# Two-block windowed-attention and spectral-filter network: one layer's units on four array tiles, two stages re-ordered

## Chip, cores and metric

The kernel runs on one core of one Trainium2 chip. The metric is device time in microseconds (us) of one execution; lower is better. The engines are PE (TensorE), DVE (VectorE), ACT (ScalarE), POOL (GpSimd) and SP (which issues most DMAs). All arithmetic of the parts that change is f32.

## The reference, cut to what matters

The input `x` has 8 images of 112 x 112 positions and 48 channels. Four residual layers follow each other.

```python
x = x + window_attention(layernorm(x))        # shifted 7x7 windows, 3 heads of 32, then a gate per image
x = x + quantized_ffn_A(layernorm(x))         # 48 -> 192 -> 48 in rounded formats
x = x + conv(layernorm(x))                    # below
x = x + quantized_ffn_B(layernorm(x))

def conv(x):
    xu = upsample_by_2_with_fft(x)            # 224 x 224
    h = xu @ W1.T + b1                        # 48 -> 192 hidden units
    h = coef[:,0] + coef[:,1]*h + coef[:,2]*(h*h)
    h = h @ W2.T + b2                         # 192 -> 48
    return lowpass_with_fft(h)[:, ::2, ::2]   # back to 112 x 112
```

## The kernel before, in words

The engines run hand-written instruction streams that meet at semaphores; each engine executes its own stream strictly in the order in which the code writes it. One semaphore starts at 1, so a wait for `n + 2` means that item `n` is done.

Each image passes four stages: *attention*, *fine*, *down*, *turn*. They are software-pipelined: while `fine` computes the convolution of image i, the same loop carries FFN A of image i + 1 (stream SA) and FFN B of image i - 1 (stream SB) as small jobs between the steps. The first image has only SA beside it, the last only SB.

**Attention** (`attend`, 16 strips per image). Per strip PE runs, in this order: `scores(n)`, `tokens(n+1)` (transposes of the next strip's inputs), `probs(n-1)` (12 transposes of the previous strip's probabilities), `queries_keys(n+1)`, `outputs(n-1)`, `project(n-2)`, `values(n+1)`. ACT empties PSUM in the order tokens, probs, exponential, queries, keys, outputs, values. DVE adds the bias (L830), takes maxima (L837), subtracts (L839), sums (L843) and normalizes (L847).

**Fine** (`body`, `step`; 56 steps of 4 fine rows per image, four steps with s = 0..3 to a body). In step n PE runs: `step_b(n+1)`, jobs of SA, `step_a(n+2)` (upsampling), `step_t(n-1)` (transposes), `step_c(n)`, `step_d(n-1)` (lowpass), then jobs of SA and SB. `step_b` is the first layer (W1) on the tile `us`: its partitions 0-48 hold one half of the rows of the step with the bias row, 64-112 the other half (s = 0, 1), 448 columns each. Units 0-127 of the two halves are two matmuls of 49 contraction rows (L1575, into banks 1 and 3). Units 128-191 of both are one full-array matmul with a block weight matrix (L1577, into bank 2). ACT squares the results (`squares`: two instructions into `hs`, L1268, then two of 64 partitions into `he`, L1271 and L1273). The linear term reaches the second layer by a copy of `us` into the free halves of `he`: DVE copies one (`step_uc`, L934), ACT the other (`linear`, 49 x 448). `step_c` is the second layer, accumulated in bank 4: two matmuls from `hs` (L1586) and two from `he` (L1589), each pair on the two column halves of the array. ACT's `step_g` copies bank 4 to `gs`. `squares` of step n+1 is issued before `step_g(n)`, and ACT runs copies for the FFN streams ahead of and behind it.

**Down** (12 groups of 4 channels): `down_t` transposes the odd samples (4 transposes, L1712), ACT copies them to `zT`, `down_f` applies the lowpass (L1720) and adds half of the even samples by four more matmuls with `half_s` (L1722) into the same accumulation. DVE adds the result to the image (`xr <- xi + ps`, L1138, channel-strided). POOL does nothing here.

**Turn** upsamples the next image along the other axis, and POOL centers the image after that.

```python
def step_c(n, par):
    p.wait_ge(ma["gs"], n + 1)
    p.wait_ge(ma["uc"], n + 2)
    p.wait_ge(ma["ul"], n + 2)
    p.wait_ge(ma["hs"], 4 * n + 3)     # the squares of step n
```

Of the kernel before, what the change touches and what calls it, by code (L numbers as in the profile page):

```python
# [16 lines left out]
ALU = mybir.AluOpType  # L17
# [13 lines left out]
def build(nc, ins, out):  # L31
# [21 lines left out]
    with ctx:  # L53
# [42 lines left out]
        half_s = sb("half_s", [W, W])  # L96
# [87 lines left out]
        he = sb("he", [128, 2, 2, PW])  # L184
# [32 lines left out]
        ta = phase("ta", "t zt f x")  # L217
# [16 lines left out]
        def _(sp):  # L234
# [16 lines left out]
            for g in range(LT):  # L251
                load(0, g)
            loads = [(ident[:, :], ins["ident"]), (ones[:, :], ins["ones"]),
                     (upT[:, :], ins["upT"]), (dnT[:, :], ins["dnT"]), (half_s[:, :], ins["half"]), (wqkv[:, :], ins["wqkv"]),
# [44 lines left out]
        NLD = 16 * (17 + 8)  # L299
# [406 lines left out]
        def _(g):  # L706
            for buf in (posb[:, :], pr[:, :, :], xT[:, :, :], qs[:, :, :], ysl[:, :, :], he[:, :, :, :]):
                nc.gpsimd.memset(buf, 0.0).then_inc(s_cm, 1)
# [69 lines left out]

            stats(0)
# [3 lines left out]
            fine(0, 1, None)  # L783
            stats(2)
            with g.Fori(1, B - 2) as i:
                attention(i + 1)
                fine(i, i + 1, i - 1)
                stats(i + 2)
            attention(B - 1)
            fine(B - 2, B - 1, B - 3)  # L790
            fine(B - 1, None, B - 2)
            g.wait_ge(ta["x"], B * NG + 1)
# [5 lines left out]
        def _(v):  # L798
# [225 lines left out]
            def body(i, j, b, c, prev=True, nxt=True):  # L1024
# [7 lines left out]
                for s in range(4):  # L1032
# [33 lines left out]
                    if s == 2:  # L1066
                        if j is not None:
                            job_relu(v, SA, na, 1)
                        if b is not None:
                            job_relu(v, SB, nb, 0)  # L1070
# [61 lines left out]
            def down(i, j, b):  # L1132
                tail_1(j, b)
                if b is not None:
                    v.wait_ge(fb["x"], b * FT + FT + 1)
                for k in range(NG):
                    v.wait_ge(ta["f"], i * NG + k + 2)
                    nc.vector.tensor_tensor(xr[:, :, k * CG:(k + 1) * CG].rearrange("p a b -> p b a"),  # L1138
                                            xi[:, bass.ds((i & 1) * W, W), k * CG:(k + 1) * CG].rearrange("p a b -> p b a"),
# [34 lines left out]
        def _(a):  # L1174
# [90 lines left out]
            def squares(n, par):  # L1265
                for k in (0, 2):
                    a.wait_ge(ma["b"], 3 * n + k // 2 + 2)
                    nc.scalar.activation(hs[:, par, k // 2, :], ps[:, 1 + k, 0:PW], ACT.Square)\  # L1268
# [5 lines left out]
                    .then_inc(ma["hs"], 1)  # L1274
# [6 lines left out]
            def linear(n, par, first=False):  # L1281
# [3 lines left out]
                copy(he[PAD:PAD + C1, par, 1, :], us[PAD:PAD + C1, :]).then_inc(ma["ul"], 1)  # L1285
# [40 lines left out]
            def body(i, j, b, c, prev=True, nxt=True):  # L1326
# [6 lines left out]
                for s in range(4):  # L1333
# [8 lines left out]
                    if s == 2:  # L1342
                        if j is not None:
                            job_evac_h(a, SA, na, 2)
# [14 lines left out]
                    if s == 2 and ks:  # L1359
                        job_std(a, rn, ks)  # L1360
# [35 lines left out]
            def down(i, j):  # L1396
                for k in range(NG):
# [3 lines left out]
                    copy(zT[:, k % 2, :], ps[0:H, 2 * (k % 2), 0:CG * W]).then_inc(ta["zt"], 1)  # L1401
                    if j is not None and k == 1:
# [34 lines left out]
        def _(p):  # L1437
# [98 lines left out]
            def gates(i, conv):  # L1536
                if conv is not None:
                    step_b(conv * UT_)
# [18 lines left out]
                if conv is not None:  # L1557
                    step_b(conv * UT_ + 1)
# [11 lines left out]
            def step_b(n):  # L1570
                p.wait_ge(ma["us"], n + 2)
                p.wait_ge(ma["hs"], 4 * n + 1)
                for s in range(2):
                    rows = slice(PAD * s, PAD * s + C1)
                    mm(ps[:, 1 + 2 * s, 0:PW], c_w1[rows, 2 * s, :], us[rows, :], start=True, stop=True)\  # L1575
# [3 lines left out]
            def step_c(n, par):  # L1579

                p.wait_ge(ma["gs"], n + 1)
                p.wait_ge(ma["uc"], n + 2)
# [5 lines left out]
                for s in range(2):  # L1588
                    i = mm(ps[PAD * s:PAD * s + PAD, 4, 0:PW], c_w2q[:, 1 + s, :], he[:, par, s, :], start=False, stop=True)  # L1589
# [20 lines left out]
            def step(n, par, first=False, left=2, middle=nothing, before_a=nothing, before_t=nothing, end=nothing):  # L1610

                if left > 0:
                    step_b(n + 1)
# [7 lines left out]
                step_c(n, par)  # L1621
# [70 lines left out]
            def fine(i, j, b):  # L1692
                if i is not None:
                    n0 = i * UT_
                    if j is None:
                        step_a(n0)
                        step_b(n0)
# [10 lines left out]
            def down_t(i, k):  # L1708
                if k > 1:
                    p.wait_ge(ta["zt"], i * NG + k)  # L1710
                for c in range(CG):
                    x = nc.tensor.transpose(ps[0:H, 2 * (k % 2), c * W:(c + 1) * W], zdn[:, H:2 * H, k * CG + c],  # L1712
                                            ident[0:W, 0:W])
                x.then_inc(ta["t"], 1)

            def down_f(i, k):
# [3 lines left out]
                mm(ps[0:H, 4 + k % 2, 0:CG * W], dnT[:, :], zT[:, k % 2, :], start=True, stop=False)  # L1720
                for c in range(CG):
# [182 lines left out]
```

## Time and profile before

| what | value |
|---|---|
| median of 3 runs | 5008.59 us (5007.98 to 5015.29) |
| the profiled execution's own time | 5013.64 us |
| span of its trace, first to last instruction | 5011.8 us |
| PE busy, share of the span | 4486.3 us, 90% |
| DVE busy | 3569.7 us, 71% |
| ACT busy | 3187.7 us, 64% |
| POOL busy | 613.9 us, 12% |

Busy shares are averages over stages with different limits, and a busy PE is not a PE at its peak. The span and the profiled execution's time differ by 1.8 us of start and end; the median lies 5.05 us below that execution. An f32 matmul appears as two instructions (two passes) in the trace, a transpose as one.

### The profile page before, as it was taken

How to read it: one execution, taken by the hardware profiler on the slowest of the kernel's cores; microseconds unless marked ns; L12 is line 12 of the kernel's file. 1: busy time of each engine (PE TensorE's matmuls, PEld its weight loads, DVE VectorE, ACT ScalarE, POOL GpSimd, SP SyncE). 2: the span in 40 equal slices, each digit the busy share in tenths (PEclk: the TensorE clock that was granted, in tenths of full speed). 3: DMA queues.
4: the chain of work that ended last, by engine and by line, in shares of the span. 5: the costliest groups of instructions: out<-in, count | busy, mean ns of one | idle time of the engine just before them, and what ended most of it. 6: DMA issues, size and time to landing. Idle time of an engine off the chain costs nothing.

```text
span 5011.8 us, 146116 instructions
## 1 busy us (share of the span) xinstructions
PE 4486.3 (90%) x51384; PEld 2841.0 (57%) x51384; DVE 3569.7 (71%) x6691; ACT 3187.7 (64%) x5870; POOL 613.9 (12%) x928
## 2 busy tenths in 40 slices
PE   3836899898998999988999889998899899999997
PEld 2715655675556745476555765566555675556554
DVE  4777766686776867767776777768677686774555
ACT  3635667576774767756775567756677476774764
POOL 4101100110001100011000200002000110100103
PEclk9856999988998989988999889998899898999996
DMA  2000000000000000000000000010000000000000
GB/s 55 1 0 2 0 0 0 20 1 4 7 7 24 1 5 7 7 23 1 6 7 7 21 1 7 7 25 2 2 7 7 24 1 5 7 7 4 8 7 22
DMA packets 29299, 43.62 MB, mean 9 GB/s; under 512 B 10760, under 2 KB 24904, under 8 KB 29064
## 3 DMA queue, kind: packets, MB, share of 16 engines
q1 hardware_dynamic: 24752, 40.37, 3.2%
q8 instruction: 158, 2.59, 0.2%
q10 hardware_dynamic: 2744, 0.01, 0.0%
q14 instruction: 77, 0.63, 0.0%
q0 software_dynamic: 1568, 0.03, 0.0%
HBM read 21.10 MB, written 19.27 MB: 8 GB/s over the span
## 4 chain that ended last, share of the span: by engine, by line
PE 68%; DVE 17%; issue 8%; ACT 3%; DVEq 1%; POOL 1%; ACTq 1%; DMA 1%; POOLq 0%; SPq 0%
PE ps L1575 9%; PE ps L1577 9%; PE ps L1566 7%; PE ps L1586 7%; PE ps L1589 6%; PE ps L1605 4%; PE ps L1598 3%; PE ps L1482 3%; DVE scratch L839 3%; DVE mx L837 3%; PE ps L1722 3%; DVE scratch L830 3%; PE ps L1470 2%; PE ps L665 2%; PE ps L1720 2%
## 5 line engine op out<-in xcount | busy, mean ns | idle before, releaser
L927 DVE COPY us<-ps 128x448 f32<-128x448 f32 x448 | 279.9, 625 | 477.0 <-PE ps L1566 465.0
L1176 ACT ACTIVATE gs<-ps 128x448 f32<-128x448 f32 x448 | 244.0, 545 | 581.8 <-PE ps L1589 575.4
L1268 ACT ACTIVATE hs<-ps 128x448 f32<-128x448 f32 x896 | 440.2, 548 | 85.7 <-PE ps L1575 81.1
L1575 PE MATMUL ps<-us,c_w 49*128 49x448 f32 x1792 | 471.7, 604 | 9.1 <-DVE us L927 8.2
L1566 PE MATMUL ps<-upT_s,ysl 112*128 112x224 f32 x1792 | 443.1, 371 | 30.9 <-POOL ysl L752 28.5
L1577 PE MATMUL ps<-us,c_w 128*128 128x448 f32 x896 | 470.0, 607 | 0.0
L1176 ACT ACTIVATE scratch<-ps 128x512 f32<-128x512 f32 (+3 forms) x512 | 399.7, 808 | 68.9 <-PE ps L1495 56.0
L1586 PE MATMUL ps<-hs,c_w2q 128*64 128x448 f32 x1792 | 441.1, 571 | 0.0
L752 POOL COPY ysl<-arena 112x192 f32 (+1 forms) x448 | 156.2, 349 | 2266.2 <-PE ps L1566 2188.6
L1589 PE MATMUL ps<-he,c_w2q 128*64 128x448 f32 x1792 | 417.6, 545 | 0.0
L1566 PEld LDWEIGHTS ps<-upT_s,ysl 112*128 112x128 f32 x1792 | 333.9, 196 | 114.6 <-issue 82.8
L636 ACT ACTIVATE scratch<-ps 128x448 f16<-128x448 f32 x630 | 321.3, 541 | 32.7 <-PE ps L665 20.9
L1577 PEld LDWEIGHTS ps<-us,c_w 128*128 128x128 f32 x896 | 136.4, 192 | 301.9 <-issue 301.9
L1605 PEld LDWEIGHTS ps<-gT,dnT_s 112*112 112x112 f32 x896 | 121.4, 174 | 317.2 <-DVE gT L939 296.1
L1598 PE MATMUL ps<-ident_s,gs 128*112 128x128 f32 x1792 | 270.4, 273 | 7.0 <-ACT scratch L636 7.0
L1176 ACT ACTIVATE xT<-ps 48x392 f32<-48x392 f32 x256 | 134.4, 525 | 210.6 <-PE ps L1447 209.1
L939 DVE COPY gT<-ps 112x384 f32<-112x384 f32 x448 | 245.7, 548 | 29.8 <-PE ps L1598 29.8
L1176 ACT ACTIVATE he<-us 49x448 f32<-49x448 f32 x448 | 257.6, 575 | 13.4 <-DVE us L927 2.6
L1605 PE MATMUL ps<-gT,dnT_s 112*112 112x192 f32 x896 | 259.5, 372 | 5.2 <-DVE gT L939 5.2
L843 DVE TENSOR_REDUCE ls<-pr 128x24 f32<-128x1176 f32 x128 | 176.4, 1378 | 120.7 <-ACT pr L1213 120.7
L1271 ACT ACTIVATE he<-ps 64x448 f32<-64x448 f32 x448 | 242.1, 540 | 19.9 <-PE ps L1577 9.1
L1495 PE MATMUL ps<-ident_s,pr 128*128 128x128 f32 x1536 | 225.5, 305 | 29.4 <-DVE pr L847 29.3
(177 smaller groups left out, 9487.0 us busy)
## 6 DMA issues: line engine op xcount, KB each, us to landing
out<-ostage SPq DMA_DIRECT2D x91, 144.0 KB
xi<-in_x SPq DMA_DIRECT2D x24, 504.0 KB
xi<-in_x SPq DMA_DIRECT2D x8, 450.0 KB
out<-ostage SPq DMA_DIRECT2D x91, 19.5 KB
xi<-in_x SPq DMA_DIRECT2D x24, 68.2 KB
out<-xb SPq DMA_DIRECT2D x3, 504.0 KB
out<-ostage SPq DMA_DIRECT2D x91, 4.5 KB
arena<-in_pos ACTq DMA_DIRECT2D x49, 0.2 KB
```

Of the source, the lines that this page charges most:

```text
L636: nc.scalar.activation(S["h16"][:, k, :], ps[:, banks[1][k], 0:PAIRS * H], ACT.Copy).then_inc(L["h16"], 1)
L927: nc.vector.tensor_copy(us[:, :], ps[:, 0, 0:PW]).then_inc(ma["us"], 1)
L939: nc.vector.tensor_copy(gT[:, :].rearrange("p (r c) -> p r c", c=C), ps[0:W, 5, :].rearrange("p (r c) -> p r c", c=PAD)[:, :, 0:C]).then_i ...
L1176: return nc.scalar.activation(dst, src, ACT.Copy)
L1268: nc.scalar.activation(hs[:, par, k // 2, :], ps[:, 1 + k, 0:PW], ACT.Square)\
L1566: i = mm(ps[:, 0, x * W2:(x + 1) * W2], ysl[:, 2 * x:2 * x + 2, :].rearrange("p a b -> p (a b)"), upT[:, :], start=True, stop=True)
L1575: mm(ps[:, 1 + 2 * s, 0:PW], c_w1[rows, 2 * s, :], us[rows, :], start=True, stop=True)\
L1577: mm(ps[:, 2, 0:PW], c_w1[:, 1, :], us[:, :], start=True, stop=True).then_inc(ma["b"], 1)
L1586: mm(ps[PAD * s:PAD * s + PAD, 4, 0:PW], c_w2q[:, 0, :], hs[:, par, s, :], start=True, stop=False)
L1589: i = mm(ps[PAD * s:PAD * s + PAD, 4, 0:PW], c_w2q[:, 1 + s, :], he[:, par, s, :], start=False, stop=True)
L1598: i = nc.tensor.transpose(ps[0:W, 5, o:o + 128], gs[:, x * W2 + half * W:x * W2 + (half + 1) * W], ident[:, :])
L1605: mm(ps[0:W, 6, 0:RW], dnT[:, :], gT[:, RW:2 * RW], start=True, stop=True).then_inc(ma["d"], 1)
```

## The change

Three edits.

1. `step_b` computes units 128-191 by four matmuls on 64 x 64 quarters of the array (s picks the rows and the bank, x the half of the columns of `us`), 224 columns each, into banks 3 and 4 instead of bank 2. Bank 4 is also the bank of `step_c`. So the four matmuls wait for `step_g` of the step before last (except where marked `early`), and `step_c(n)` waits for all four `squares` of step n+1. `he` gets a new layout; the copies of `us` become two of 224 columns each on DVE and on ACT; the second matmul pair of `step_c` becomes four of 224 columns. On ACT, SA's third copy of a body moves from ahead of the squares of s = 2 to behind them; DVE swaps two `job_relu`.
2. In `down` the even samples are transposed too (4 more transposes), ACT copies them with a factor 0.5 into `hs`, POOL adds them to the image (`xr <- xi + hs`, channel-strided, 112 x 448), and DVE adds the lowpass result (`xr <- xr + ps`). The four `half_s` matmuls go, with their constant and its DMA.
3. In `attend`, PE runs `probs(n-1)` right behind `scores(n)`, and `outputs(n-1)` ahead of `queries_keys(n+1)`; ACT empties probs ahead of tokens.

```diff
@@ POOL @@
+            def down(i, b):
+                if b is not None:
+                    g.wait_ge(fb["x"], b * FT + FT + 1)
+                for k in range(NG):
+                    g.wait_ge(ta["ze"], i * NG + k + 2)
...
+                    nc.gpsimd.tensor_tensor(xr[:, :, k * CG:(k + 1) * CG].rearrange("p a b -> p b a"),
+                                            xi[:, bass.ds((i & 1) * W, W), k * CG:(k + 1) * CG].rearrange("p a b -> p b a"),
+                                            hs[0:H, 0, k % 2, :].rearrange("p (b a) -> p b a", b=CG), ALU.add)\
+                        .then_inc(ta["xe"], 1)
@@ DVE @@
-                nc.vector.tensor_copy(he[0:C1, par, 0, :], us[0:C1, :]).then_inc(ma["uc"], 1)
+                for s in range(2):
+                    i = nc.vector.tensor_copy(he[0:C1, par, 1, s, :], us[PAD * s:PAD * s + C1, W2:2 * W2])
+                i.then_inc(ma["uc"], 1)
...
+                    v.wait_ge(ta["xe"], i * NG + k + 2)
                     v.wait_ge(ta["f"], i * NG + k + 2)
@@ ACT @@
+                if not first:
+                    probs(n - 1)
                 if not last:
                     tokens(n + 1)
-                if not first:
-                    probs(n - 1)
...
-                nc.scalar.activation(he[PAD:128, par, 0, :], ps[PAD:128, 2, 0:PW], ACT.Square)\
-                    .then_inc(ma["hs"], 1)
-                nc.scalar.activation(he[0:PAD, par, 1, :], ps[0:PAD, 2, 0:PW], ACT.Square)\
-                    .then_inc(ma["hs"], 1)
+                for x in range(2):
+                    r = slice(PAD * x, PAD * x + PAD)
+                    nc.scalar.activation(he[r, par, x, :, :], ps[r, 3:5, 0:W2], ACT.Square).then_inc(ma["hs"], 1)
...
-                copy(he[PAD:PAD + C1, par, 1, :], us[PAD:PAD + C1, :]).then_inc(ma["ul"], 1)
+                for s in range(2):
+                    i = copy(he[PAD:PAD + C1, par, 0, s, :], us[PAD * s:PAD * s + C1, 0:W2])
+                i.then_inc(ma["ul"], 1)
...
+                    a.wait_ge(ta["te"], i * NG + k + 2)
+                    if k > 1:
+                        a.wait_ge(ta["xe"], i * NG + k)
+                    nc.scalar.activation(hs[0:H, 0, k % 2, :], ps[0:H, 2 * (k % 2) + 1, 0:CG * W], ACT.Copy, scale=0.5)\
+                        .then_inc(ta["ze"], 1)
@@ PE @@
                 scores(n)
+                if not first:
+                    probs(n - 1, early=second or third)
                 if not last:
                     tokens(n + 1)
                 if not first:
-                    probs(n - 1, early=second or third)
+                    outputs(n - 1, 1 - par)
                 if not last:
                     queries_keys(n + 1)
-                if not first:
-                    outputs(n - 1, 1 - par)
...
-                mm(ps[:, 2, 0:PW], c_w1[:, 1, :], us[:, :], start=True, stop=True).then_inc(ma["b"], 1)
+                if not early:
+                    p.wait_ge(ma["gs"], n)
+                    p.sem_inc(s_apart, 1)
+                for s, x in ((0, 0), (1, 1), (0, 1), (1, 0)):
+                    rows, to = slice(PAD * s, PAD * s + C1), slice(PAD * x, PAD * x + PAD)
+                    i = mm(ps[to, 3 + s, 0:W2], c_w1[rows, 1, to], us[rows, x * W2:(x + 1) * W2], start=True, stop=True)
+                i.then_inc(ma["b"], 1)
...
+                if after:
+                    p.wait_ge(ma["hs"], 4 * n + 9)
...
-                for s in range(2):
-                    i = mm(ps[PAD * s:PAD * s + PAD, 4, 0:PW], c_w2q[:, 1 + s, :], he[:, par, s, :], start=False, stop=True)
+                for x in range(2):
+                    for s in range(2):
+                        i = mm(ps[PAD * s:PAD * s + PAD, 4, x * W2:(x + 1) * W2], c_w2q[:, 2 - x, :], he[:, par, x, s, :],
+                               start=False, stop=(x == 1))
...
+                for o, done, free in ((1, "t", "zt"), (0, "te", "ze")):
+                    if k > 1:
+                        p.wait_ge(ta[free], i * NG + k)
+                    for c in range(CG):
+                        x = nc.tensor.transpose(ps[0:H, 2 * (k % 2) + 1 - o, c * W:(c + 1) * W],
+                                                zdn[:, o * H:(o + 1) * H, k * CG + c], ident[0:W, 0:W])
+                    x.then_inc(ta[done], 1)
...
-                mm(ps[0:H, 4 + k % 2, 0:CG * W], dnT[:, :], zT[:, k % 2, :], start=True, stop=False)
-                for c in range(CG):
-                    x = mm(ps[0:H, 4 + k % 2, c * W:(c + 1) * W], zdn[:, 0:H, k * CG + c], half_s[:, :],
-                           start=False, stop=(c == CG - 1))
-                x.then_inc(ta["f"], 1)
+                mm(ps[0:H, 4 + k % 2, 0:CG * W], dnT[:, :], zT[:, k % 2, :], start=True, stop=True).then_inc(ta["f"], 1)
```

## Rows read from the trace of the kernel before

**Rows 1.** Chain that ended last inside one image's fine stage (2382 to 2727): shares.

```profile
by line: PE ps L1575 15.1%; PE ps L1577 14.9%; PE ps L1566 12.3%; PE ps L1586 11.2%; PE ps L1589 9.6%; PE ps L1605 6.2%; PE ps L1598 5.5%; issue 5.3%; PE ps L665 3.5%; PE ps L679 2.9%; PE ps L683 2.7%; PE ps L668 2.4%; DVE scratch L602 2.1%
```

**Rows 2.** Timeline, one body of fine, PE and ACT: start us, us, engine, what.

```profile
2550.08 1.02 PE L1575 MATMUL ps<-us,c_w 49*128 49x448 f32 x4
...
2553.85 0.97 PE L1586 MATMUL ps<-hs,c_w2q 128*64 128x448 f32 x4
...
2557.14 1.02 PE L1575 MATMUL ps<-us,c_w 49*128 49x448 f32 x4
...
2558.10 1.02 PE L1577 MATMUL ps<-us,c_w 128*128 128x448 f32 x2
2558.19 0.98 ACT L1268 ACTIVATE hs<-ps 128x448 f32<-128x448 f32 x2 [0.52 <-PE ps L1575]
...
2558.95 0.36 PE L652 MATMUL ps<-identb,scratch 112*96 112x112 bf16 x4
...
2559.76 0.54 ACT L1273 ACTIVATE he<-ps 64x448 f32<-64x448 f32 x1
...
2560.50 0.97 PE L1586 MATMUL ps<-hs,c_w2q 128*64 128x448 f32 x4
...
2562.84 0.58 ACT L1176 ACTIVATE he<-us 49x448 f32<-49x448 f32 x1
...
2564.31 0.97 ACT L1268 ACTIVATE hs<-ps 128x448 f32<-128x448 f32 x2
...
2566.35 0.97 PE L1586 MATMUL ps<-hs,c_w2q 128*64 128x448 f32 x4
...
2572.40 0.97 PE L1586 MATMUL ps<-hs,c_w2q 128*64 128x448 f32 x4
...
2574.88 0.65 PE L1575 MATMUL ps<-us,c_w 49*128 49x448 f32 x2
```

**Rows 3.** Timeline, one attention strip: ACT's copy of the queries, then PE's values.

```profile
2263.47 0.82 ACT L1195 ACTIVATE qs<-ps 96x784 f32<-96x784 f32 x1
...
2264.43 0.89 PE L1470 MATMUL ps<-wqkv_s,xT 48*64 48x96 f32 x32 [0.40 <-ACT qs L1195]
```

**Rows 4.** Groups by shape on ACT: line, shapes, count | busy us, mean ns | idle.

```profile
L555 ACT ACTIVATE st<-st 112x24 f32<-112x24 f32 x72 | 16.1, 224 | 1.8
```

**Rows 5.** Timeline, one group of the down stage and the start of the next.

```profile
2735.26 0.56 PE L1712 MATMUL ps<-ident_s,arena 112*112 112x112 f32 x4
...
2735.58 0.98 DVE L1138 TENSOR_TENSOR xr<-xi,ps 112x448 f32<-112x448 f32 x1 [1.49 <-PE ps L1722]
2735.65 0.92 PE L1720 MATMUL ps<-zT,dnT_s 112*112 112x448 f32 x2
2735.85 0.55 ACT L1176 ACTIVATE zT<-ps 112x448 f32<-112x448 f32 x1 [2.03 <-PE ps L1712]
...
2736.40 1.60 PE L1722 MATMUL ps<-half_s,arena 112*112 112x112 f32 x8
...
2737.84 0.56 PE L1712 MATMUL ps<-ident_s,arena 112*112 112x112 f32 x4
```

**Rows 6.** Groups by shape on POOL.

```profile
L746 POOL TENSOR_TENSOR xs<-xa,ln_r 112x336 f32<-112x336 f32 x128 | 96.3, 753 | 840.5 <-PE ps L1447 838.3 <-POOL xa L741 2.2
...
L432 POOL TENSOR_TENSOR xb<-xr,arena 112x384 f16 x9 | 18.5, 2052 | 4.5 <-DVE arena L426 4.5
```

**Rows 7.** Instructions of L830, one image; then full clock: duration min/median/max, first and last start.

```profile
L830 DVE TENSOR_TENSOR scratch<-ps,bias_s x16: 1372/1383/1384, 2201.6 to 2342.6; 128x1176 f32<-128x1176 f32 x16
...
L830 DVE TENSOR_TENSOR scratch<-ps,bias_s x3: 1373/1373/1374, 2258.1 to 2276.0; 128x1176 f32<-128x1176 f32 x3
```

**Rows 8.** Two stretches of attention: length, busy PE, PEld, DVE, ACT, POOL, PEclk, DMA.

```profile
2333.80:2336.00 2.20, 2.20 (x12) 2.20 (x11) 2.13 (x3) 1.35 (x3) 0.00 (x0) 0.50 0.00 0
2336.00:2339.50 3.50, 3.50 (x114) 2.35 (x113) 2.56 (x3) 3.50 (x5) 0.00 (x0) 0.99 0.00 0
```

**Rows 9.** Timeline of PE in the first of these stretches.

```profile
2333.75 2.60 PE L1495 MATMUL ps<-ident_s,pr 128*128 128x128 f32 x12
```

More of the change, by code:

```diff
@@ L253, in _ @@
             loads = [(ident[:, :], ins["ident"]), (ones[:, :], ins["ones"]),
-                     (upT[:, :], ins["upT"]), (dnT[:, :], ins["dnT"]), (half_s[:, :], ins["half"]), (wqkv[:, :], ins["wqkv"]),
+                     (upT[:, :], ins["upT"]), (dnT[:, :], ins["dnT"]), (wqkv[:, :], ins["wqkv"]),
                      (wout[:, :], ins["wout"]), (bout[:, :], ins["bout"].partition_broadcast(H)),
@@ L706, in _ @@
         def _(g):
[L707 removed]
+            for buf in (posb[:, :], pr[:, :, :], xT[:, :, :], qs[:, :, :], ysl[:, :, :], he[:, :, :, :, :]):
                 nc.gpsimd.memset(buf, 0.0).then_inc(s_cm, 1)
@@ L783, in _ @@
             fine(0, 1, None)
+            down(0, None)
             stats(2)
@@ L787, in _ @@
                 fine(i, i + 1, i - 1)
+                down(i, i - 1)
                 stats(i + 2)
@@ L790, in _ @@
             fine(B - 2, B - 1, B - 3)
+            down(B - 2, B - 3)
             fine(B - 1, None, B - 2)
+            down(B - 1, B - 2)
             g.wait_ge(ta["x"], B * NG + 1)
@@ L1066, in body @@
                     if s == 2:
+                        if b is not None:
+                            job_relu(v, SB, nb, 0)
                         if j is not None:
                             job_relu(v, SA, na, 1)
-                        if b is not None:
-                            job_relu(v, SB, nb, 0)
                     if s == 3:
@@ L1358, in body @@
                             job_square(a, rn, ks, nb + 1 if b is not None and nxt else None)
-                    if s == 2 and ks:
-                        job_std(a, rn, ks)
+                    if s == 2:
+                        if j is not None:
+                            job_evac_h(a, SA, na, 2)
+                        if ks:
+                            job_std(a, rn, ks)
                     if s == 3 and j is not None:
@@ L1537, in gates @@
                 if conv is not None:
-                    step_b(conv * UT_)
+                    step_b(conv * UT_, early=True)
                 p.wait_ge(ga["csum"], i + 2)
@@ L1557, in gates @@
                 if conv is not None:
-                    step_b(conv * UT_ + 1)
+                    step_b(conv * UT_ + 1, early=True)
                 p.wait_ge(ga["gbc"], i + 2)
@@ L1568, in step_a, with step_b @@
                 i.then_inc(ma["a"], 1)
-            def step_b(n):
+            def step_b(n, early=False):
                 p.wait_ge(ma["us"], n + 2)
@@ L1574, in step_b, with step_c @@
                     rows = slice(PAD * s, PAD * s + C1)
-                    mm(ps[:, 1 + 2 * s, 0:PW], c_w1[rows, 2 * s, :], us[rows, :], start=True, stop=True)\
+                    mm(ps[:, 1 + s, 0:PW], c_w1[rows, 2 * s, :], us[rows, :], start=True, stop=True)\
                         .then_inc(ma["b"], 1)
-                mm(ps[:, 2, 0:PW], c_w1[:, 1, :], us[:, :], start=True, stop=True).then_inc(ma["b"], 1)
-            def step_c(n, par):
+                if not early:
[5 more added lines that the diff above has]
+                i.then_inc(ma["b"], 1)
+            def step_c(n, par, after=True):
                 p.wait_ge(ma["gs"], n + 1)
+                if after:
+                    p.wait_ge(ma["hs"], 4 * n + 9)
                 p.wait_ge(ma["uc"], n + 2)
@@ L1612, in step @@
                 if left > 0:
-                    step_b(n + 1)
+                    step_b(n + 1, early=first)
                 middle()
@@ L1620, in step @@
                     step_t(n - 1)
-                step_c(n, par)
+                step_c(n, par, after=left > 0)
                 if not first:
@@ L1696, in fine @@
                         step_a(n0)
-                        step_b(n0)
+                        step_b(n0, early=True)
                         step_a(n0 + 1)
```

36 lines of the change are left out of this document (14 added, 22 removed).

## The prediction, made before the change was run

> **What bounds the kernel now.** I read the page first (PE is busy 90% of the span, more than any other engine), then each stage by itself, since a stage has its own limit. In fine, the longest stage, the chain that ended last is PE nearly throughout: its lines carry about 85%, and "issue" 5% [rows 1]. So the timeline of one body comes next [rows 2]. The reader is to see four rounds of step_b (L1575), step_c (L1586) and the next step_b, 24.80 us from the first L1575 to the one of the next body. From step_c to step_c the four intervals are 6.65, 5.85 and 6.05 us, and 6.25 back to the next body's first (24.80 less the others). ACT works beside PE and finishes the squares just ahead of step_c: those begun at 2558.19 end at 2560.30, step_c starts at 2560.50. That costs nothing yet, because step_c(n) needs the squares of step n, which are a whole step old.
>
> In down, one group takes 2.58 us of PE (2735.26 to 2737.84): 0.39 transposes, 0.75 lowpass, 1.44 the eight half_s passes [rows 5]. DVE waits 1.49 us per group for L1722 and ACT 2.03 for the transposes, so PE is the bound.
>
> In attention at full clock, a strip takes 8.95 us, from one bias add to the next, and DVE is the limit: PE itself waits 0.40 us for the queries before `values` [rows 3, 7]. Over one whole image the strips average 9.40 us (141.0 us for 15 intervals) [rows 7]; the rest comes with stretches in which the granted clock is 0.5 [rows 8].
>
> **Edit 1, the four tiles.** On PE, step_b and what leads to the next instruction take 1.81 us (2557.14 to 2558.95) [rows 2]. L1577 starts 0.96 after L1575, of which 0.75 is two passes of 448 columns (as L1720 shows [rows 5]) and 0.21 a change of weights and array division. Four tiles side by side would need 0.375 for their two passes of 224 columns, and one more change of 0.21 to get back to the full array: 0.96 + 0.375 + 0.21 = 1.55. So PE saves about 0.25 us per step. That tiles of 64 x 64 do run side by side, `values` shows: its 32 passes of 96 columns take 0.89 us [rows 3], against 2.57 one after another at L1720's rate (0.75 us for 896 columns).
>
> The new waits decide what is left of it. The wait of the four tiles for step_g of the step before last costs nothing: step_g ends just before the linear copy starts (2562.84), and the tiles would come 0.96 after L1575, past 2564.0 [rows 2]. The other one is on the path: step_c(n) now waits for the squares of step n+1, issued in the same step. The squares start 1.05 after L1575 at the earliest (2558.19 less 2557.14) and last 2.11. The handover from ACT to PE takes 0.14 (2264.29 to 2264.43) [rows 3]. So step_c cannot start before L1575 + 3.30, while the distances now are 3.77 and 3.36 in the first two steps and less in the others: ACT's speed takes over from PE's.
>
> ACT also gets slower. Its linear copy ends 2.92 after step_c (2563.42 less 2560.50) and becomes two of 224 columns. A copy of 24 columns takes 0.224 [rows 4], one of 448 takes 0.58 [rows 2], so a line between them gives 0.39 each: 0.22 more with a gap of 0.02. The copy then ends at 3.14. From there, step_c to step_c:
> - into s = 1: two FFN copies first, 0.89 (2563.42 to 2564.31), then 2.11 + 0.14: 6.28, was 5.85.
> - into s = 2: again two, since the third moved behind the squares: 6.28, was 6.05.
> - into s = 3: PE still sets it, 2.48 to the next L1575, then 3.77 less 0.25: 6.00, was 6.25.
> - into s = 0: 3.29 less 0.04 that the FFN job waits less, then 3.30: 6.55, was 6.65.
>
> Together 25.11 against 24.80, or 0.31 lost per body. With 13.75 bodies per image and 8 images: **+34 us**. I cost the first and last image like the others; they carry one FFN stream each.
>
> Bounds: if two halves cost exactly what one copy costs, the two middle intervals shrink by 0.22 each and the body gains 0.13 (-14 us); if each half costs as much as the whole (0.58 and a gap), the body loses 1.28 (+141 us). I take the line, as both its ends are ACT copies within one partition set or less. DVE's copy also splits; it feeds step_c two steps later, and that distance hides what the second half adds; without it, it would cost a few tenths per step. The moved FFN copy runs while PE does step_c (1.7 us); DVE's swapped job_relu waits for it there and is needed only a step later. The second pair of step_c keeps its columns in all.
>
> **Edit 2, down.** PE's group becomes 0.39 + 0.39 + 0.75 = 1.53. ACT's two copies (0.55 each) and DVE's add (0.98) [rows 5] fit under that. The POOL add is in no row. Low end: 2.24 ns per element, as in its 336-element multiply: 1.00 us. High end: 5.34 ns, as in its slowest adds: 2.39 us [rows 6]. I take 1.7, nearer to the low end: DVE's channel-strided add costs 2.19 ns per element [rows 5] against 1.17 of its contiguous L830 (1.373 us for 1176) [rows 7], and the same stride on POOL would make 1.00 into some 1.5 to 1.9. So POOL sets the group at 1.7 and saves 0.88. Twelve groups give 10.6, less 1.5 for the longer way in and out (one more copy of 0.55 and an add of 0.98): 9.1 per image, **-73 us** in all; with the ends -89 (PE sets 1.53) and -6. POOL is moved past nothing but the wait for the last FFN add of SB; its centering of the next image but one comes later in turn, after the reloads. SP's reload still waits for DVE's last add. The constant's DMA at the start is 24 against 25 and lies under the rest of the loads: 0.
>
> **Edit 3, attention.** The DVE round of 8.95 has no instruction less, so at full clock nothing can be gained; the cover for the reorder is PE's 0.40 of waiting. Now `outputs` follows the transposes with only `tokens` between and waits for ACT's copies, perhaps 0.6, while the wait before `values` goes. I put 0 there, with +0.2 on some 110 strips as the bad end (+22). A gain is possible above 8.95: 0.45 on 15 strips of 8 images is 54 us, which went with the half clock. The new order leaves no wait of PE beside `project`. I take a quarter: **-15 us**, ends +22 and -54.
>
> **Sum.** 34 - 73 - 15 = -54, against the profiled execution's 5013.64, which is 4959.6. The median lies 5.05 lower, so I predict 4955 us.
>
> **Rivals.** *PE keeps its 0.25 in every step* (squares early enough): -112 instead of +34, 4809 us. Against it: step_c would have to start below L1575 + 3.30. *The round trip through ACT is dearer*: each half copy costs what the whole did, fine loses 141 and the time is 5062, slower than before. It decides against the change once a body loses more than 0.8 us, that is 88 us, what down and attention give. For it: a copy of 24 columns already takes 0.224 [rows 4]. *The POOL add is dear*: at 2.39 down gives back all but 6, and 34 - 6 - 15 makes 5022. The slowest POOL adds ran beside busy DVE work, which down has less of. *The tiles do not run side by side*, so the edit doesn't do what it says: 1.5 us instead of 0.375 on PE, 0.87 more than now per step, over 5300 us. `values` speaks against it.
>
> *Transposes do not hold the clock up*: down would be half transposes, and at the lower level its group would take 3.06 instead of 2.58, +46 in place of -73, so 5074 us. Against it: in a stretch of 2.2 us with nothing but transposes on PE [rows 9] the clock was granted at 0.5, and right behind it at 0.99 [rows 8], so it rose from 1.2 to 2.4 GHz out of transposes alone. The Trainium skill's page TensorE: Matmul & The Clock Gate (Part 4: PE-mode transpose) states that transposes do not count as busy in the way matmuls do. By that rule the first of these times would stand, by the rows the forecast; the trace disagrees with the page.
>
> **Chances.** Forecast 0.60, PE's full saving 0.08, dear round trip 0.14, dear POOL add 0.11, clock 0.04, tiles 0.03. A measurement of this kernel can tell about 0.2% (10 us) from no change. Faster by more than that: nearly all of the first, the second, and a little of the POOL case with attention's gain, 0.66; within it 0.08; slower 0.26. The range reaches from 4870 (fine at -14, the rest a little better than taken) to 5062 (the dear round trip); it leaves out PE's full saving, the clock and the tiles.
>
> **What would show it.** Fine: L1577 replaced by eight passes within about 0.4 us; step_c starting 0.14 behind the last square in three steps of four, with PE idle there waiting for ACT; body 25.1. Down: group 1.7, ended by POOL. Attention: 8.95 at full clock, fewer stretches at half clock. The prediction is wrong if PE does not wait for the squares, if the ACT halves are not near 0.39, or if the POOL add is far from 1.7.

## The result and the profile after

The changed kernel takes 4956.23 us (median of 4 runs, 4954.03 to 4957.81), the kernel before on the same chip 5011.94: a ratio of 0.9893, 95% interval [0.9877, 0.9908], some 54 us less. The forecast was 4955. The total is met; of its three terms, fine came as forecast, down gave less and attention gave more. The table sums stages of the profiled executions, one of each kernel; fine runs from VectorE's first write of its output to TensorE's first transposes of down, down from there to the first product of the turn, attention from its first transposes to the start of fine. Of down and attention the seven images are counted that have both ends; "end" is the last down with the last FFN behind it. The columns make up 56.3 of the 59.8 us; the rest lies in stages that are not listed.

| us | span | fine, 8 images | down, 7 | end | attention, 7 |
|---|---|---|---|---|---|
| before | 5011.8 | 2643.0 | 227.1 | 109.5 | 1384.1 |
| after | 4952.0 | 2682.1 | 192.0 | 95.5 | 1337.8 |
| difference | -59.8 | +39.1 | -35.1 | -14.0 | -46.3 |

**Fine.** The timeline of one body after, PE and ACT (start us, us, engine, what):

```profile
2647.80 0.97 PE L1615 MATMUL ps<-hs,c_w2q 128*64 128x448 f32 x4 [0.38 <-ACT he L1287]
...
2653.78 0.97 PE L1615 MATMUL ps<-hs,c_w2q 128*64 128x448 f32 x4
...
2657.02 1.02 PE L1596 MATMUL ps<-us,c_w 49*128 49x448 f32 x4
...
2657.97 0.61 PE L1603 MATMUL ps<-us,c_w 49*64 49x224 f32 x8
2658.07 0.98 ACT L1283 ACTIVATE hs<-ps 128x448 f32<-128x448 f32 x2 [0.47 <-PE ps L1596]
2658.51 0.40 PE L651 MATMUL ps<-identb,scratch 112*96 112x112 bf16 x4
...
2658.93 1.09 ACT L1287 ACTIVATE he<-ps 64x448 f32<-64x448 f32 x2
...
2660.35 0.97 PE L1615 MATMUL ps<-hs,c_w2q 128*64 128x448 f32 x4 [0.19 <-issue]
...
2666.65 0.97 PE L1615 MATMUL ps<-hs,c_w2q 128*64 128x448 f32 x4 [0.50 <-ACT he L1287]
...
2672.95 0.97 PE L1615 MATMUL ps<-hs,c_w2q 128*64 128x448 f32 x4 [0.38 <-ACT he L1287]
```

From step_c (L1615) to step_c this body shows 5.98, 6.57, 6.30 and 6.30 us, forecast 6.00, 6.55, 6.28 and 6.28; in [rows 2] it was 6.25, 6.65, 5.85 and 6.05. The tiles run side by side: the FFN product behind them starts 1.49 after L1596 (2658.51 less 2657.02), where it was 1.81, so TensorE does save 0.32. It then waits for the squares, which begin 1.05 after L1596 and end at 2660.02; step_c starts 0.33 behind them. TensorE's groups by line over some 12 bodies give the sum of that wait (line, shapes, count | busy us, mean ns | idle just before, and who ended it). The tiles (L1603), which wait for the copied result of the step before last, have no idle time in front of them:

```profile
L1615 PE MATMUL ps<-hs,c_w2q 128*64 128x448 f32 x192 | 46.7, 564 | 13.3 <-ACT he L1287 11.0 <-issue 2.2
...
L1603 PE MATMUL ps<-us,c_w 49*64 49x224 f32 x376 | 28.6, 375 | 0.0
```

ScalarE's halved copy, from its groups by shape in the same stretch:

```profile
L1191 ACT ACTIVATE he<-us 49x224 f32<-49x224 f32 x92 | 35.6, 387 | 1.7
```

**Attention.** One image's strips as a window of the kernel before (length; busy PE, PEld (weight loads), DVE, ACT, POOL; PEclk, the granted clock, where 1.00 is 2.4 GHz and 0.50 is 1.2; DMA):

```profile
1604.40:1745.90 141.50, 129.91 (x3834) 105.23 (x3832) 118.61 (x114) 100.80 (x174) 23.03 (x28) 0.90 0.00 1
```

The same image after:

```profile
1589.90:1724.90 135.00, 122.25 (x3834) 98.89 (x3832) 123.06 (x115) 99.78 (x174) 29.21 (x28) 0.95 0.00 1
```

At full clock a strip takes 8.95 as before [rows 7]; the half-clock stretches behind the first two strips are gone (behind them the granted clock is 1.00 from 1607.9 to 1724.9, and was 0.94 from 1624.4 to 1745.9 before). TensorE's waits in seven strips at full clock, after, are one per strip (us in total, times, longest):

```profile
PE ps L1529 <- ACT scratch L1191: 4.4, 7, 0.7
```

**Down.** The timeline of one stage after, GpSimd and VectorE:

```profile
2713.98 0.96 DVE L1153 TENSOR_TENSOR xr<-xr,ps 112x448 f32<-112x448 f32 x1 [0.57 <-PE ps L1752]
2713.99 1.37 POOL L784 TENSOR_TENSOR xr<-xi,hs 112x448 f32<-112x448 f32 x1 [0.21 <-ACT hs L1421]
...
2715.52 0.94 DVE L1153 TENSOR_TENSOR xr<-xr,ps 112x448 f32<-112x448 f32 x1 [0.57 <-PE ps L1752]
...
2717.07 1.37 POOL L784 TENSOR_TENSOR xr<-xi,hs 112x448 f32<-112x448 f32 x1 [0.17 <-issue]
2717.09 1.37 DVE L547 SCALAR_TENSOR_TENSOR st<-st,epst 112x8 f32<-112x8 f32 x1 [0.18 <-DVE st L543]
...
2719.87 6.68 POOL L784 TENSOR_TENSOR xr<-xi,hs 112x448 f32<-112x448 f32 x5 [1.43 <-ACT hs L1421]
...
2722.12 0.22 DVE L559 RECIPROCAL st<-st 112x8 f32<-112x8 f32 x1
...
2722.63 1.30 DVE L563 TENSOR_TENSOR st<-st 112x8 f32<-112x8 f32 x1
...
2723.96 1.29 DVE L565 SCALAR_TENSOR_TENSOR st<-st 112x8 f32<-112x8 f32 x1
...
2725.28 1.68 DVE L579 TENSOR_TENSOR xb<-scratch,st 112x384 f32<-112x384 f32 x1
2726.89 1.82 DVE L1153 TENSOR_TENSOR xr<-xr,ps 112x448 f32<-112x448 f32 x2
```

The GpSimd add takes 1.37, less than TensorE's group: the adds L1153 at the start follow each other at 1.54 (2713.98 to 2715.52), where a group took 2.58 [rows 5]. But VectorE's small FFN operations of 112 x 8, in a row from 2722.63 on, take 1.3 each, and L579 behind them 1.68. The next add of VectorE then comes at 2726.89, so TensorE, which needs the PSUM bank back, waits; its waits in this stage:

```profile
PE ps L1752 <- DVE xr L1153: 3.9, 2, 3.7
```

The windows of the end and of the steady part:

```profile
2724.30:2732.80 8.50, 4.78 (x16) 3.02 (x16) 5.82 (x6) 1.71 (x4) 3.39 (x3) 0.80 0.00 1
2712.00:2720.00 8.00, 7.81 (x51) 5.69 (x50) 6.24 (x7) 4.58 (x12) 5.61 (x5) 1.00 0.01 2
```

One hole of 3.7 us, and half clock behind it: a stage went from 32.6 to only 27.5. Half clock at the start of a stage (0.50 over its first 4.7 us) is not new: the kernel before had 0.58 there.

### The profile page after: what moved, and what is told of

The parts are those of the page before. It is cut to its first block, busy times and chain, and to the rows that moved or that the text cites. A ratio compares the mean times of both kernels' runs of the same rounds, so it can differ in the third digit from the quotient of the medians.

```text
span 4952.0 us, 156584 instructions
## 1 busy us (share of the span) xinstructions
PE 4270.5 (86%) x55480; PEld 2765.3 (56%) x55480; DVE 3713.7 (75%) x7139; ACT 3282.8 (66%) x6414; POOL 804.4 (16%) x1024
## 4 chain that ended last, share of the span: by engine, by line
PE 41%; DVE 23%; issue 16%; ACT 15%; ACTq 2%; DVEq 1%; POOL 1%; DMA 1%; POOLq 0%; SPq 0%
PE ps L1615 7%; PE ps L1619 6%; PE ps L1596 5%; ACT he L1287 5%; PE ps L1587 4%; DVE scratch L853 3%; DVE mx L851 3%; DVE scratch L844 3%; DVE ls L857 3%; ACT pr L1228 3%; ACT scratch L635 3%; PE ps L1636 2%; PE ps L1603 2%; PE ps L678 2%; ACT he L1191 2%
## 5 line engine op out<-in xcount | busy, mean ns | idle before, releaser
L1615 PE MATMUL ps<-hs,c_w2q 128*64 128x448 f32 x1792 | 442.7, 572 | 113.4 <-ACT he L1287 89.9
L1587 PE MATMUL ps<-upT_s,ysl 112*128 112x224 f32 x1792 | 467.5, 385 | 30.9 <-POOL ysl L751 28.5
L1287 ACT ACTIVATE he<-ps 64x448 f32<-64x448 f32 x896 | 481.7, 538 | 11.0
L1596 PE MATMUL ps<-us,c_w 49*128 49x448 f32 x1792 | 473.9, 606 | 6.4 <-DVE us L941 6.2
L1619 PE MATMUL ps<-he,c_w2q 128*64 128x224 f32 x3584 | 422.4, 356 | 0.0
L1619 PEld LDWEIGHTS ps<-he,c_w2q 128*64 128x64 f32 x3584 | 268.6, 139 | 247.0 <-issue 209.0
L949 DVE COPY he<-us 49x224 f32<-49x224 f32 x896 | 241.7, 270 | 201.5 <-PE ps L1619 193.8
L1587 PEld LDWEIGHTS ps<-upT_s,ysl 112*128 112x128 f32 x1792 | 316.4, 197 | 98.8 <-issue 64.9
L1191 ACT ACTIVATE he<-us 49x224 f32<-49x224 f32 x896 | 346.9, 387 | 18.6 <-DVE us L941 2.4
L1603 PE MATMUL ps<-us,c_w 49*64 49x224 f32 x3584 | 279.8, 383 | 0.0
L1603 PEld LDWEIGHTS ps<-us,c_w 49*64 49x64 f32 x3584 | 94.7, 133 | 303.5 <-issue 303.5
L1228 ACT ACTIVATE pr<-scratch 128x1176 f32<-128x1176 f32 x128 | 154.5, 1207 | 125.4 <-DVE scratch L853 125.2
```

The source lines that it names most:

```text
L1191: return nc.scalar.activation(dst, src, ACT.Copy)
L1228: nc.scalar.activation(pr[:, :, 0:TOK], sx[:, :, :, :].rearrange("p h j k -> p (h j) k"), ACT.Exp).then_inc(at["exp"], 1)
L1287: nc.scalar.activation(he[r, par, x, :, :], ps[r, 3:5, 0:W2], ACT.Square).then_inc(ma["hs"], 1)
L1587: i = mm(ps[:, 0, x * W2:(x + 1) * W2], ysl[:, 2 * x:2 * x + 2, :].rearrange("p a b -> p (a b)"), upT[:, :], start=True, stop=True)
L1596: mm(ps[:, 1 + s, 0:PW], c_w1[rows, 2 * s, :], us[rows, :], start=True, stop=True)\
L1603: i = mm(ps[to, 3 + s, 0:W2], c_w1[rows, 1, to], us[rows, x * W2:(x + 1) * W2], start=True, stop=True)
```

## The experiments

All times are medians; each ratio is to the kernel before on the same chip. Stages are sums over one profiled execution.

**The three edits, each alone, and the change without the first.** Each is the diff's own part on the kernel before: e_tiles the tiles with the split copies, the squares and the moved FFN copy, e_down the transposes with the GpSimd add, e_attn the order of TensorE and ScalarE in attention; e_no_tiles has the last two.

> The kernel before with edit 1 alone (four tiles, split copies, moved FFN copy). If the changed kernel's fine stage is read rightly (a stage of 343.9 us against 338.7), fine loses some 37 us and nothing else moves: about 37 us slower than before, body 25.1 us. Rival: the loss in fine came from its neighbours (the other two edits), and PE's 0.3 us per step is a gain by itself: up to 110 us faster, body below 24.0.

> The kernel before with edit 2 alone (even samples by transposes, added on GpSimd). Theory from the changed kernel's trace: PE sets a group at 1.53 us, but VectorE's small FFN operations and its adds are stretched beside the GpSimd adds and a hole of several us opens in the middle, so a down stage loses some 5 us and the time falls by about 41 us. The prediction's step: GpSimd sets the group at 1.7 us, 73 us faster. Rival: the hole belongs to fine's new order (edit 1), then alone it gives the whole 12 x 1.05 us per image, 89 us.

> The kernel before with edit 3 alone (probabilities right behind scores). Theory: it keeps the clock up, strips stay at 8.95 us through the image, 6 to 7 us per image: 47 to 57 us faster. The prediction's step: a quarter of that, 15 us faster. Rival: the gain in attention is there only because down ends differently (edit 2) and the clock enters attention high: then alone 0 to 10 us.

> The changed kernel without edit 1 (edits 2 and 3 on the kernel before). Theory: it loses nothing in fine (body 24.8), so it is some 37 us faster than the changed kernel, about 4919 us, and beats both. Rival: the edits are not additive (the tiles pay elsewhere, or fine's slack is used up), and it stands at the changed kernel's 4956 us or above.

| | us | ratio | fine | down, 7 | attention, 7 |
|---|---|---|---|---|---|
| e_tiles | 5047.78 | 1.0082 [1.0058, 1.0105] | 2684.9 | 229.3 | 1367.0 |
| e_down | 4942.10 | 0.9873 [0.9854, 0.9892] | 2642.3 | 188.6 | 1358.1 |
| e_attn | 4970.89 | 0.9928 [0.9908, 0.9948] | 2643.3 | 227.9 | 1341.5 |
| e_no_tiles | 4920.35 | 0.9829 [0.9810, 0.9848] | 2642.2 | 188.0 | 1345.6 |

Edit 1 by itself costs 0.8% (41 us of 5011, interval 29 to 53), and fine is 41.9 longer; the rival of a gain falls. Edit 2 by itself gives 64 us (54 to 73), more than the 41 expected, edit 3 36 us (26 to 46), less than the 47 to 57 expected. Down is about as long with edit 2 alone as in the changed kernel, so the hole is not edit 1's doing. Edits 2 and 3 together give 86 us (76 to 95), not 100, a difference at the edge of what these intervals can tell. That part of the gain can be had only once, as both shorten attention (by 26.0 and 42.6 alone, 38.5 together), is not shown: e_tiles leaves attention as it was and still has 17.1 less of it, so one execution's attention moves by that much. The kernel without edit 1 is faster than the changed one, as expected.

**The two halves of edit 3.** Both on the kernel before. In e_probs_only the transposes of the probabilities go ahead (and ScalarE's copy of them ahead of its copy of the tokens), in e_outputs_only the product with the values:

```diff
 e_probs_only
-                if not last:
-                    tokens(n + 1)
                 if not first:
                     probs(n - 1, early=second or third)
                 if not last:
+                    tokens(n + 1)
                     queries_keys(n + 1)
...
 e_outputs_only
                     probs(n - 1, early=second or third)
+                    outputs(n - 1, 1 - par)
                 if not last:
                     queries_keys(n + 1)
-                if not first:
-                    outputs(n - 1, 1 - par)
```

> The kernel before with the first half of edit 3: TensorE makes the transposes of the probabilities right behind the scores and ScalarE copies them first, but outputs stays behind the queries and keys, next to project. Theory A (what counts is that outputs and project no longer stand together, so TensorE's pauses are spread): the stretches at half clock stay, the strips of an image stay near 141 us and the gain is under 15 us. Theory B (what counts is that the probabilities are made early): the strips fall to 136 us and the time by 36 us, as with the whole edit.

> The kernel before with the second half of edit 3: outputs ahead of the queries and keys, the transposes of the probabilities stay behind tokens. Theory A: the strips fall to 136 us and the time by some 36 us. Theory B: the strips stay near 141 us and the gain is under 15 us; it may even lose, since outputs then waits for ScalarE's copies right behind the transposes, up to 0.6 us per strip, 60 us.

The first takes 5105.57 us (1.0167 [1.0133, 1.0201]), the second 5199.48 us (1.0384 [1.0347, 1.0420]). Both theories fall. Each half alone makes TensorE pause at full clock for one copy of ScalarE's that now comes second. Its waits in two strips of e_probs_only (us in total, times, longest):

```profile
PE ps L1454 <- ACT xT L1176: 2.9, 2, 1.5
```

The fourth image's strips there, as a window (its eight images take 150.6 to 168.9 us):

```profile
1642.20:1811.00 168.80, 145.49 (x3836) 120.15 (x3835) 124.88 (x115) 101.43 (x174) 28.36 (x28) 0.81 0.00 1
```

The waits in three strips of e_outputs_only:

```profile
PE ps L1508 <- ACT scratch L1176: 4.5, 3, 1.5
```

And the fourth image's strips (160.4 to 169.8 us over the eight):

```profile
1677.70:1846.70 169.00, 144.98 (x3836) 116.37 (x3834) 120.69 (x115) 104.53 (x174) 21.77 (x28) 0.81 0.00 1
```

In both a pause of 1.5 us per strip, and a clock of 0.81 over the image. Only together do the halves cover each copy: ScalarE copies the probabilities while TensorE does tokens and waits 0.6, and copies the tokens while TensorE does outputs.

**A longer pause in the new order.** On the changed kernel:

```diff
...
+                copy(dummyp[:, :], ps[:, 7, 0:448])
                 copy(pT[:, 2, :, :].rearrange("p j q -> p (j q)"), ps[:, 7, :]).then_inc(at["pts"], 1)
```

> The changed kernel with one more copy of 128 x 448 on ScalarE (some 0.54 us, into a buffer that nobody reads) ahead of the last copy of the probabilities, so that TensorE's one pause of a strip, 0.6 us in front of outputs, becomes 1.1 to 1.2 us; order and work of TensorE stay. Theory (the length of TensorE's pauses decides whether the clock stays up): the half clock comes back as in the two halves of edit 3, which pause for 1.5 us, and an image's strips go from 136 to 150 us or more at a clock below 0.90, the time up by 110 us or more. Rival (the order itself keeps the clock, whatever the pause): a strip at full clock grows to some 9.5 us and no half clock appears, 143 us per image at a clock of 0.95, the time up by 40 to 65 us.

It takes 4987.11 us (0.9953 [0.9937, 0.9968]), 31 more than the changed kernel. TensorE's waits in six strips are 1.0 to 1.1 us each, and a strip at full clock takes 9.3:

```profile
PE ps L1531 <- ACT scratch L1192: 6.4, 6, 1.1
```

One image's strips, as a window:

```profile
1600.00:1737.00 137.00, 119.86 (x3720) 97.44 (x3724) 121.61 (x114) 103.95 (x183) 29.05 (x28) 0.96 0.00 1
```

The clock stays at 0.96, so the length of the pause alone is not what lost the clock before: there the pauses at full clock were shorter (0.4 in front of `values` [rows 3], with others of 0.2 to 0.3). Pauses of 1.5 us, as in the two halves, were not tried in the new order. Neither expectation on the time is met; the rival's account of the clock is. The other profiled executions agree that the order matters: with the old order (the kernel before, e_tiles, e_down) every one of the eight images falls back to half clock behind its first two strips, for 3.4 to 24 us; with the whole of edit 3 none does in the changed kernel, e_attn, e_no_tiles or e_pause.

**The waits that edit 1 added.** On the changed kernel step_c writes bank 6 in place of 4 and step_d bank 5 in place of 6, so the tiles share no bank with step_c. ScalarE's and VectorE's reads of these banks move along, and so does one wait of an FFN product, not shown:

```diff
...
-                if not early:
-                    p.wait_ge(ma["gs"], n)
-                    p.sem_inc(s_apart, 1)
...
-                if after:
-                    p.wait_ge(ma["hs"], 4 * n + 9)
...
-                    mm(ps[PAD * s:PAD * s + PAD, 4, 0:PW], c_w2q[:, 0, :], hs[:, par, s, :], start=True, stop=False)
+                    mm(ps[PAD * s:PAD * s + PAD, 6, 0:PW], c_w2q[:, 0, :], hs[:, par, s, :], start=True, stop=False)
...
-                mm(ps[0:W, 6, 0:RW], dnT[:, :], gT[:, RW:2 * RW], start=True, stop=True).then_inc(ma["d"], 1)
+                mm(ps[0:W, 5, 0:RW], dnT[:, :], gT[:, RW:2 * RW], start=True, stop=True).then_inc(ma["d"], 1)
...
                 p.wait_ge(ma["gt"], n + 1)
+                p.wait_ge(ma["z"], n + 1)
```

> The changed kernel with the second product of a step in PSUM bank 6 in place of bank 4, and the last product (the lowpass of a step) in bank 5 in place of 6. The four tiles then share no bank with step_c, so both waits that edit 1 added are gone (step_c for the squares of the next step, the tiles for the copy of the result); in their place the transposes of a step and one FFN product wait for VectorE's last operation of the step before. Theory (the wait for the squares costs fine its gain): TensorE keeps its 0.3 us per step, body 24.0 or less, 80 to 130 us faster than the changed kernel. Rival (ScalarE's and VectorE's longer rounds set the step in any case): body within 0.2 us of 25.1, the time within 20 us of 4956.

It takes 4873.96 us (0.9717 [0.9693, 0.9740]), 82 less than the changed kernel, at the low end of the theory's range. The timeline of one body of its fine:

```profile
2426.68 1.02 PE L1596 MATMUL ps<-us,c_w 49*128 49x448 f32 x4
...
2428.59 1.09 ACT L1287 ACTIVATE he<-ps 64x448 f32<-64x448 f32 x2
...
2429.57 0.97 PE L1610 MATMUL ps<-hs,c_w2q 128*64 128x448 f32 x4
...
2450.79 1.02 PE L1596 MATMUL ps<-us,c_w 49*128 49x448 f32 x4
```

step_c (here L1610) in TensorE's groups by line, over some 12 bodies:

```profile
L1610 PE MATMUL ps<-hs,c_w2q 128*64 128x448 f32 x200 | 48.6, 565 | 0.0
```

step_c starts at 2429.57, before the squares end (2429.68), and never waits; the body takes 24.11 (the theory had 24.0 or less), fine 2575.3 over all images. Then the wait for the squares alone was put back:

```diff
+                if after:
+                    p.wait_ge(ma["hs"], 4 * n + 9)
```

> The kernel with moved banks (its fine body was 24.1 us) with one of the two removed waits put back, though nothing needs it now: step_c waits for all the squares of the next step. Theory (this wait, that is ScalarE's chain behind TensorE's first product, is what costs fine): body back at 25.0 to 25.2 us, 80 to 110 us slower than with moved banks, at or a little above the changed kernel's 4956. Rival (the other wait, of the tiles for the copied result, was the dear one): body stays within 0.3 of 24.1 us, the time near 4874.

It takes 4988.39 us (0.9945 [0.9930, 0.9960]), fine 2706.9. Its groups by line show step_c waiting for ScalarE again:

```profile
L1612 PE MATMUL ps<-hs,c_w2q 128*64 128x448 f32 x180 | 43.8, 564 | 12.3 <-ACT he L1287 10.2 <-issue 2.1
```

So this one wait is worth 114 us in that kernel, a little over the 80 to 110 expected. In the profiled executions fine alone is 131.6 longer, against 20 more of attention in e_banks, where the second and third strip of two images ran mostly at half clock. It stands above the changed kernel: its body is 25.42 against 25.15, and the surplus is in one step of the four, where an FFN product now waits for VectorE's last operation of the step before. There step_b starts 3.24 after step_c, in the changed kernel 2.96.

**The small operations in down.** First GpSimd's add cut to 112 x 8 on the changed kernel, with VectorE's add reading the input itself; the even samples are then missing from the result, so the run tells of time only:

```diff
...
-                    nc.gpsimd.tensor_tensor(xr[:, :, k * CG:(k + 1) * CG].rearrange("p a b -> p b a"),
+                    nc.gpsimd.tensor_tensor(xr[:, 0:2, k * CG:(k + 1) * CG].rearrange("p a b -> p b a"),
...
-                                            xr[:, :, k * CG:(k + 1) * CG].rearrange("p a b -> p b a"),
+                                            xi[:, bass.ds((i & 1) * W, W), k * CG:(k + 1) * CG].rearrange("p a b -> p b a"),
```

> The changed kernel with GpSimd's add of a group cut from 112 x 448 to 112 x 8 and VectorE's add reading the input itself, so that the even samples are left out of the result. Theory (VectorE's small operations are held up while a GpSimd add runs): those of 1.3 to 1.7 us fall to 0.2 to 0.6, the hole of 3.7 us in front of TensorE goes, and a down stage falls from 27.5 to some 22 us (12 groups of 1.54 and the ends): 35 to 45 us faster than the changed kernel. Rival (the hole comes from the order of VectorE's tails alone): the small operations stay as long and the stage stays above 26 us.

It takes 4911.06 us (0.9788 [0.9770, 0.9807]), a down stage 20.0 to 21.6; the rival of the order alone falls. The timeline has the same operations at their plain length:

```profile
2697.68 0.17 DVE L547 SCALAR_TENSOR_TENSOR st<-st,epst 112x8 f32<-112x8 f32 x1 [0.17 <-DVE st L543]
...
2701.98 0.17 DVE L563 TENSOR_TENSOR st<-st 112x8 f32<-112x8 f32 x1
...
2702.18 0.20 DVE L565 SCALAR_TENSOR_TENSOR st<-st 112x8 f32<-112x8 f32 x1
```

Then all the work kept, and one small operation put behind each add:

```diff
...
+                for _ in range(4):
+                    add()
+                tail_2(j)
+                for _ in range(2):
+                    add()
+                tail_3(j, add)
...
+            between()
             v.wait_ge(jb["nt1"], rn + 2)
```

> The changed kernel with the small VectorE operations of the FFN tail in down spread out, one behind each of the adds 5 to 9, in place of five in a row behind add 6. Nothing is left out. Theory (a small operation with two SBUF inputs ends only when the running GpSimd add ends): each still takes 1.3 to 1.7 us less what the add before it used, but one of them fits into what VectorE has left of a group's 1.54 us; TensorE's hole of 3.7 us and the half clock behind it go, a down stage falls from 27.5 to 21.5 to 23 us, 30 to 45 us faster than the changed kernel. Rival (each small operation stretches by 1 us wherever it stands and every group is late): stage above 26 us, within 10 us of 4956.

It takes 4919.41 us (0.9818 [0.9789, 0.9847]), 37 less than the changed kernel, a down stage 20.3 to 22.0. Its timeline:

```profile
2699.66 6.71 POOL L788 TENSOR_TENSOR xr<-xi,hs 112x448 f32<-112x448 f32 x5 [1.44 <-ACT hs L1433]
...
2702.41 0.99 DVE L1160 TENSOR_TENSOR xr<-xr,ps 112x448 f32<-112x448 f32 x1
2703.28 0.46 DVE L565 TENSOR_TENSOR st<-st 112x8 f32<-112x8 f32 x1
2703.74 0.98 DVE L1160 TENSOR_TENSOR xr<-xr,ps 112x448 f32<-112x448 f32 x1
2704.61 0.46 DVE L568 SCALAR_TENSOR_TENSOR st<-st 112x8 f32<-112x8 f32 x1
2705.07 0.98 DVE L1160 TENSOR_TENSOR xr<-xr,ps 112x448 f32<-112x448 f32 x1
```

The small operation still ends when a GpSimd add ends (five adds of 1.34 from 2699.66; the third and fourth end at 2703.69 and 2705.03), but VectorE's own add has used up most of that time, so it costs 0.46. TensorE's wait for VectorE in this stage is down from 3.9 us to:

```profile
PE ps L1764 <- DVE xr L1160: 0.2, 1, 0.2
```

**Both repairs together.**

> Moved banks and spread small operations together, nothing left out. Theory: the gains add, 4874 less 30 to 45, so 4829 to 4844 us, and it beats both kernels. Rival (with fine and down both shorter the clock or another engine sets the time): above 4860 us.

The time is 4836.15 us (0.9638 [0.9601, 0.9675]), as the theory had it: fine 2575.6, down 146.0, both as in the kernels with one repair. It beats both kernels of this case. Its attention is at 1369.3, some 30 above the changed kernel's: in two of the eight images the second and third strip stayed mostly at half clock, as in e_banks. Why that happens in some images was not tried, so the new order does not keep the clock up in every case.

## Why the prediction was right in the total and wrong in two terms

**Fine: +34 forecast, +39 in the stage, +41 alone.** Right, mechanism and size. Two of its inputs missed and cancelled: the squares take 1.95 from start to end, not 2.11, since the first of `he` now begins at 2658.93, before the last of `hs` ends at 2659.05, and the handover to step_c takes 0.33, not 0.14. (The one row it was taken from is of an instruction with a single wait, step_c has several in a row; that this makes the difference is not shown.) The floor of 3.30 measured 3.33. The linear halves came at 387 ns, forecast 0.39. That the cover is the wait and not ScalarE's work as such, e_banks and e_banks_wait show: the same copies and squares, and a body of 24.11 without the wait. The rival "TensorE keeps its 0.25 in every step" was therefore open to a kernel with other banks, where it gave 0.7 of its 1.0 per body (24.80 to 24.11).

**Down: -73 forecast, -49 measured (35.1 and 14.0).** The failed step is "So POOL sets the group at 1.7 and saves 0.88", in two ways. The size: the add takes 1.37, 3.1 ns per element, so TensorE sets the group at 1.54 and more than forecast was to be had; e_spread reaches 11.4 us per image (227.1 less 147.1, over 7), forecast 9.1. What was left out: GpSimd's adds hold up VectorE's operations with two SBUF inputs, which e_tiny_add and e_spread show to be worth 45 and 37 us. I counted VectorE's add of 0.98 as the only thing that had to fit under a group and did not price the FFN tail that stands between the adds. The Trainium skill's page SBUF — State Buffer (section SBUF: two separate sides) states this as an exclusive lock: of a VectorE operation with two SBUF inputs and a GpSimd one that reads SBUF, the one that starts first holds a shared port pair for its whole length. The trace agrees: L547, begun 0.02 behind a GpSimd add, ends with it (2718.46 and 2718.44) after 1.37, against 0.17 beside the cut add; the reciprocal (0.22) and the adds with a PSUM operand (0.96) are not held up.

**Attention: -15 forecast, -46 in the stage, -36 alone.** The failed step is "I take a quarter". A quarter of the 54 us had no row behind it. No gain at full clock, the pause of 0.6 in front of `outputs` and the lost wait in front of `values` came as forecast. The half clock was put at 54 us above 8.95; 44 of that came back (the strips of eight images went from 1130.0 to 1085.9). So most of what the forecast left out was to be had, though e_tiles shows that one execution's attention can differ by 17 us with the order unchanged. What in the old order brought the clock down is not settled: a pause of up to 1.1 us per strip does not do it in the new order, shorter ones did in the old.

**The rivals.** The dear round trip and the dear GpSimd add are refuted by 387 ns and 1.37 us, the tiles one after another by 0.61 for the four. The clock of a down made half of transposes: the window 2712.00 to 2720.00 shows 1.00, so the rival's group at the lower level does not come. The Trainium skill's page TensorE: Matmul & The Clock Gate (Part 4: PE-mode transpose) states that transposes do not count as busy in the way matmuls do. No lower clock comes of it in this window, but as the other half of each group is matmuls, the window does not test transposes alone.

So the forecast landed by luck: 24 us too much in down and some 30 too little in attention cancelled.

## What to carry to other kernels

Time saved on TensorE was lost here because step_c shared a PSUM bank with the tiles and had to wait until ScalarE had emptied it; it came back once the banks were moved. So look for the wait that the new bank layout needs, before counting columns. When work moves to GpSimd, list every VectorE operation with two SBUF inputs that will run beside it; here one behind each VectorE add that reads PSUM was hidden, several in a row were not. An order that is better only as a whole must be tried as a whole: the halves here lost 1.7 and 3.8%.

## What was unexpected of the hardware

- A VectorE operation of 112 x 8 with two SBUF inputs takes 0.17 us beside the cut add and up to 1.37 beside a GpSimd add of 112 x 448; it ends when that add ends.
- The handover from ScalarE to TensorE was 0.33 us at step_c, which has several waits in a row, and 0.14 at `values`, which has one.
- TensorE pausing 1.0 to 1.1 us in each strip kept a granted clock of 1.00 behind the first two strips (e_pause, 1617.8 to 1737.0); in the order before, pauses of 0.2 to 0.4 came with stretches at 0.50.
